# A fused decoder layer on one core: first queries from centred weights ahead of the norm, values added on TensorE, and a reordered front, junction and tail

## Chip, core and metric
The kernel runs on one core of one Trainium2 chip. The metric is the device time of one execution in microseconds. Three timed runs of the kernel before gave 149.05, 149.30 and 149.69 us, median 149.3. One further execution was profiled.

## What is computed
The layer is a decoder layer with a norm after each part, on `x` of 2 batches x 256 tokens x 128 channels, all in float32:

```
x = norm(x + self_attention(x))      # 16 heads of width 8; the attended axis has length 2
x = norm(x + cross_attention(x, ctx, mask))   # 16 heads, 256 queries, 512 keys per batch
x = norm(x + moe(x))                 # top 2 of 8 experts plus one shared, 128 -> 512 -> 128, gelu
norm(x) = (x - mean(x)) / sqrt(var(x) + 1e-5)
```

The self attention sees the two batches as its sequence of length two, so each head has two scores per token, and its softmax is a comparison of two numbers. Cross attention is the large part: scores of 256 x 512 for each of 32 head and batch pairs, with one mask for all. The norms have no weights.

## The kernel before
The whole program is one function, `decoder_layer`, with one hand-written instruction list for each engine. Nothing is scheduled for the author: each engine runs its own list in order, and a `wait_ge` on a semaphore holds back everything behind it on that engine.

**Front (0 to about 24 us).** SyncE issues the input DMAs in one fixed order (L337 to L347). TensorE first runs `WARM` matmuls on a zero tile (L774), then projects the self-attention queries of batch 0 (`queries(0)`, L811, into bank 0, the bias ahead of it by `self_bias`, L805), the difference of the two keys (L848) and the values (L855). `self_product`, `self_scores`, `self_probs` and `self_values` on VectorE (L1217 to L1241) make the attended tile `att`; `tiles_t` (L783) transposes it on TensorE, ScalarE copies it back with the value bias (L647), and `product` (L792) projects it with `out_w` into bank 3. There `x` and the output bias already stand (L864). `norm` (L1243) takes mean and variance, GpSimd raises the variance to the power -0.5 (`inv_sqrt`, L458), and `norm_end` (L1264) writes the normed tile `x1`. `x1` is transposed again (L783), copied by ScalarE (L575) and projected by `wq` into bank 4 (L792). That is `q0`, the cross-attention queries of batch 0.

**Parts of float32 numbers.** The cross-attention scores are made of bf16 matmuls: queries and keys are split into three bf16 parts each. The first four heads' query parts are made by ScalarE and VectorE (L661 to L667, L1296 to L1300), the others' by GpSimd (`split_q0`). `q_rows` (L799) transposes the query parts of one pair of heads. Keys come from `keys(b)` (L816), one matmul of 512 columns; then `key_part(j, b)` on ScalarE (L566) takes part j out of PSUM, and `key_rest(j, b)` on TensorE (L835) subtracts it in PSUM, so that the next part can be taken: the three parts of one batch go back and forth between the two engines. Parts of head pairs 0 and 1 are put into rows by `head_rows` (L830) and `take_head` (L626); all others go out to DRAM (`store_heads`, L355, one DMA after the third part) and come back as rows of `kx` (`head_rows` on SyncE, L363, 12 DMAs a batch). `mask_bias` on GpSimd (L449) makes an additive mask, `mask_tiles` (L824) and `take_mask` (L621) turn it.

**Cross attention (about 19 to 83 us).** Step r, 0 to 15, is one pair of heads of one batch. `scores(r, q)` (L921) makes two tiles of 128 queries x 512 keys in banks 7, 0, 1; `row_max(r, q)` (L1311) on VectorE adds the mask and takes each row's maximum; GpSimd splits the maximum (L482, L483); `turn_negmax(r)` (L799) transposes it; `scores_t(r, j)` (L942, L950) makes the scores the other way round with mask and maximum included; ScalarE takes the exponential (L695); `values` (L965) multiplies by the context values, which `context_values(b)` (L1026) has made. Lists such as `v_after_t1` and `a_after_t0` put the other tiles (output projection of batch 1, its norm, its queries) between these steps. `v_tiles` and `a_tiles` number the PSUM tiles, and a matmul waits until the tile three or four before it is free.

**Experts (about 83 to 141 us).** 36 steps, each with `up(s)` (L1090), gelu on ScalarE (L600), a high part (L610 or L1462), a low part on VectorE (`hidden_low`, L1472), and `down(s)` (L1114). `accumulate` and `accumulate_end` (L1423 to L1454) add an expert's result. Small products share bank 6 (`turn`) in the order of `turns`; `between` says after which step they come. At the start, `up(1)` waits for all tiles that VectorE reads. At step 2 VectorE makes the second residual and its statistics (`add_residual`, L1278, L1246); `x2_t1` on TensorE waits for that norm. At step 32 VectorE makes the statistics of the finished batch 0 (L1246).

## Time and profile before

| | |
|---|---|
| median of three timed runs | 149.3 us (149.05 to 149.69) |
| the profiled execution's own time | 148.34 us |
| its span, first to last instruction | 146.5 us |
| TensorE matmuls, busy | 133.5 us (91% of the span) |
| VectorE, ScalarE, GpSimd, busy | 111.1, 109.6, 60.0 us |
| share of TensorE in the chain that ended last | 70% |

A timeline row gives the start from the span's first instruction, the duration, the engine, the line of the kernel, what is written and read, the shape and the count; rows that touch are merged, and a bracket gives the idle time ahead of the row and who ended it. PE is TensorE, PEld its weight loads, DVE VectorE, ACT ScalarE, POOL GpSimd, SPq the issuing of DMAs by SyncE. A float32 matmul is recorded as two rows, and a merged row of several matmuls includes about 0.17 us of the last one's way to PSUM.

### The profile page before, as it was taken

The numbers are of one execution on the slowest core, as the hardware profiler recorded it, in microseconds if no ns is written. First come the engines' busy times: TensorE is split into PE (matmuls) and PEld (weight loads), VectorE is DVE, ScalarE is ACT, GpSimd is POOL, SyncE is SP. The second block draws the span as 40 slices with busy tenths as digits, with TensorE's granted clock in tenths as the row PEclk, the third lists the DMA queues.
The fourth block names the chain that finished last, engine by engine and source line by source line (L and its number), as shares of the span: only waits on it lengthen the run. The fifth ranks groups of instructions, "written<-read, shape, count | busy, mean of one in ns | idle before, by whom it ended". The sixth has DMA issues, their size and how long they took to land.

```text
span 146.5 us, 3444 instructions
## 1 busy us (share of the span) xinstructions
PE 133.5 (91%) x1112; PEld 84.9 (58%) x1114; DVE 111.1 (76%) x328; ACT 109.6 (75%) x218; POOL 60.0 (41%) x107
## 2 busy tenths in 40 slices
PE   7997978879999999999989899799999999999940
PEld 6764563424333333334334469799788888899920
DVE  6283779896798888887995275779988878777783
ACT  0525887895979698969869977887898798999700
POOL 8547771174849949694966800201000000000201
PEclk9999999999999999999999999999999999999997
DMA  3970446726220542534231000430035000000002
GB/s 95 254 273 6 137 128 186 211 69 167 61 71 9 145 139 76 145 86 134 72 88 60 2 0 5 156 134 0 0 106 185 2 0 0 0 4 4 0 0 72
DMA packets 10339, 12.02 MB, mean 82 GB/s; under 512 B 2817, under 2 KB 6610, under 8 KB 10322
## 3 DMA queue, kind: packets, MB, share of 16 engines
q1 hardware_dynamic: 9458, 11.73, 27.7%
q10 hardware_dynamic: 864, 0.08, 0.4%
q8 instruction: 9, 0.15, 0.4%
q14 instruction: 8, 0.07, 0.1%
HBM read 10.48 MB, written 1.06 MB: 79 GB/s over the span
## 4 chain that ended last, share of the span: by engine, by line
PE 70%; DVE 8%; issue 8%; DMA 4%; POOL 4%; ACT 2%; SPq 1%; POOLq 1%; DVEq 0%; ACTq 0%
PE bank L1090 16%; PE bank L1114 14%; PE bank L965 11%; PE bank L942 6%; PE bank L950 6%; PE bank L921 4%; DMA region_p<-ctx_w 4%; PE bank L799 4%; DVE region_j L1311 3%; PE bank L792 2%; POOL rstd L458 2%; PE bank L783 2%; PE bank L983 1%; DVE stats L1246 1%; POOL x L532 1%
## 5 line engine op out<-in xcount | busy, mean ns | idle before, releaser
L1311 DVE CUSTOM_DVE_ANT_0 region_j<-bank,mbias 128x512 bf16<-128x512 f32 x64 | 41.5, 688 | 8.0 <-PE bank L921 7.3
L695 ACT ACTIVATE region_p<-bank 128x512 f32<-128x512 f32 x64 | 34.8, 598 | 7.5 <-PE bank L950 7.0
L1090 PE MATMUL bank<-x_parts,split 128*128 128x256 f32 (+1 forms) x156 | 31.8, 329 | 0.6 <-DVE region_x L1320 0.6
L1114 PE MATMUL bank<-h_parts,split 128*128 128x256 f32 (+1 forms) x156 | 31.1, 325 | 0.6 <-DVE h_parts L1472 0.6
L458 POOL TENSOR_TENSOR rstd<-vare,row 128x2 f32<-128x2 f32 x6 | 5.0, 832 | 52.1 <-DVE vare L1257 52.0
L1090 PEld LDWEIGHTS bank<-x_parts,split 128*128 128x128 f32 x156 | 23.7, 189 | 4.0 <-issue 0.8
L1114 PEld LDWEIGHTS bank<-h_parts,split 128*128 128x128 f32 x156 | 23.8, 190 | 3.4 <-DVE h_parts L1472 1.0
L474 POOL TENSOR_TENSOR split<-raw,split 128x512 fp32r<-128x512 f32 x18 | 22.8, 1273 | 1.0 <-ACT split L583 0.7
L965 PE MATMUL bank<-region_p,vx 128*16 128x256 f32 x256 | 19.3, 383 | 0.3
L600 ACT ACTIVATE region_m<-bank,col 128x256 f32<-128x256 f32 (+1 forms) x26 | 13.6, 554 | 3.9 <-PE bank L1090 3.0
L1472 DVE TENSOR_TENSOR h_parts<-region_p,h_parts 128x512 fp32r<-128x512 f32 x18 | 12.4, 689 | 5.0 <-ACT h_parts L610 4.8
L1472 DVE TENSOR_TENSOR h_parts<-region_m,h_parts 128x512 fp32r<-128x512 f32 x18 | 12.3, 688 | 2.4 <-ACT h_parts L610 1.9
L600 ACT ACTIVATE region_p<-bank,col 128x256 f32<-128x256 f32 (+1 forms) x26 | 13.6, 552 | 0.8 <-PE bank L1090 0.6
L921 PE MATMUL bank<-kx,qx_t 64*128 64x512 bf16 x64 | 12.3, 378 | 1.9 <-DVE rowmax L1311 1.6
L942 PE MATMUL bank<-mbias_t,ident_b 64*64 64x512 bf16 x64 | 12.9, 399 | 0.4 <-ACT region_p L695 0.2
L942 PE MATMUL bank<-region_m,ident_b 64*64 64x512 bf16 x64 | 12.9, 400 | 0.0
L950 PE MATMUL bank<-qm_t,kx 64*128 64x256 bf16 x128 | 12.5, 274 | 0.0
L610 ACT ACTIVATE h_parts<-region_p 128x512 fp32r<-128x512 f32 x18 | 11.4, 632 | 0.8
L482 POOL CAST qx<-rowmax 128x4 bf16<-128x4 f32 x16 | 3.3, 204 | 16.9 <-DVE rowmax L1311 16.3
L799 PEld LDWEIGHTS bank<-ident_b,qx 128*128 128x128 bf16 x64 | 3.7, 97 | 8.6 <-POOL qx L483 4.4
L965 PEld LDWEIGHTS bank<-region_p,vx 128*16 128x16 f32 x256 | 4.8, 94 | 6.4 <-issue 3.6
L942 PEld LDWEIGHTS bank<-mbias_t,ident_b 64*64 64x64 bf16 x64 | 3.5, 103 | 8.5 <-ACT region_p L695 6.2
(176 smaller groups left out, 201.0 us busy)
## 6 DMA issues: line engine op xcount, KB each, us to landing
raw<-w SPq DMA_DIRECT2D x18, 256.0 KB, 2.7
region_p<-weights SPq DMA_DIRECT2D x8, 256.0 KB, 3.8
heads<-region_p SPq DMA_DIRECT2D x2, 384.0 KB, 3.2
kx<-heads SPq DMA_DIRECT2D x12, 64.0 KB
region_p<-ctx_w SPq DMA_DIRECT2D x1, 640.0 KB, 6.2
kx<-heads SPq DMA_DIRECT2D x12, 48.0 KB
region_m<-mask SPq DMA_DIRECT2D x1, 512.0 KB, 7.0
region_x<-x_t_w SPq DMA_DIRECT2D x1, 256.0 KB, 2.6
```

Source lines behind the costliest of these rows:

```text
L474: pool.tensor_tensor(w_low[m], raw_of(m), w_high[m].bitcast(F32), ALU.subtract).then_inc(wl_ready, 1)
L600: act.activation(hs(s)[:, k * w:(k + 1) * w], bank[s % 4][:, k * w:(k + 1) * w], ACT.Gelu, bias=col[:, at_:at_ + 1]).then_inc(gelu_done, 1)
L610: act.activation(h_high[:, s % SLOTS, :], hs(s), ACT.Copy).then_inc(high_by_a, 1)
L695: act.activation(pt[:, (2 * r + s) % (2 * GH), 512 * j:512 * j + 512], a_bank(("T", r, j, s))[:, :], ACT.Exp, scale=HEAD_SCALE).then_inc(a ...
L921: pe.matmul(v_bank(("S", r, q, s))[:, :], qx_t[half, a, q * P:(q + 1) * P], kx[half, b, a, :], start=True, stop=True).then_inc(v_full, 1)
L942: pe.matmul(a_bank(("T", r, j, s))[keys_k, :], ident_b[rows_k, rows_k], (mbias_s if s else mbias_t)[rows_k, 2 * j:2 * j + 2, :].rearrange( ...
L950: mm = pe.matmul(a_bank(("T", r, j, s))[:, k * S:(k + 1) * S], kx[half, b, a, keys:keys + P], qm_t[half, r % 2, :], start=False, stop=(k = ...
L965: mm = pe.matmul(bank[6][32 * g:32 * g + VROWS, 0:S], vx[:, b * KT + k, GH * a + g, :], pt[:, (GH * i + g) % (2 * GH), k * S:(k + 1) * S], ...
L1090: mm = pe.matmul(bank[s % 4][:, cols], lhs[2 * o][:, w], rhs[:, b:b + n, :].rearrange("p b n -> p (b n)"), start=(k == 0), stop=(k == 2))
L1114: mm = pe.matmul(down_bank(g)[:, 0:width], lhs[2 * o + 1][:, (hc + i) * P:(hc + i + 1) * P], rhs[:, s % SLOTS, i * width:(i + 1) * width], ...
L1311: dve.tensor_tensor_reduce(junk[:, n % 4, :], v_bank(("S", r, q, s))[:, :], mbias[:, q, :], 1.0, LOWEST, ALU.add, ALU.max, rowmax[:, 2 * b ...
L1472: dve.tensor_tensor(h_low[:, s % SLOTS, :], hs(s), h_high[:, s % SLOTS, :].bitcast(F32), ALU.subtract).then_inc(low_ready, 1)
```

## The change
- `WARM` goes from 20 to 34, and the first exponential table is asked for by a one-column exponential ahead of the data.
- Bias products of the self attention come behind the weights' matmuls instead of ahead of them.
- ctx and its weights are loaded by four DMAs instead of one, of which only the key weights and batch 0 come early; `wq` has its own DMA; two small DMAs on ScalarE's queue are issued later.
- The self-attention values of batch 0 are made in turned form on TensorE, and the weighed difference is added there; VectorE's addition for batch 0 goes.
- `wq` is centred by a matmul with (identity - 1/128). The residual itself is copied, turned and multiplied by the centred weights while its norm is being worked out; VectorE then scales each row by `rstd` and adds the bias. `norm_end` for batch 0 comes at step 2.
- The second half of the mask bias moves from GpSimd to VectorE. The self-attention work of batch 1 moves: product and scores ahead of the norm, probabilities behind the queries, values between the row maxima of steps 0 and 1.
- On TensorE, `head_rows(1)`, `mask_tiles(1)` and `keys(1)` move behind the first score matmuls.
- Key parts are stored by three DMAs a batch, each as soon as its part is there, and read back by six DMAs instead of twelve.
- `up(1)` waits only for the tiles of its own bank. The second residual comes ahead of `hidden_low(2)`. The statistics of the finished batch 0 move from step 32 to step 34, and the last but one accumulation behind the last `hidden_low`.

The diff, cut to its core:

```diff
-KPART = (0, 1, 2, 0, 1, 0)
+KRUNS = ((0, 3), (3, 2), (5, 1))
 SPLIT = 4
 AHEAD = 4
...
-    sp.dma_start(cw[:, :], ctx_w).then_inc(in_cw, 16)
+    sp.dma_start(cw[:, B * SK:B * SK + P], ctx_w[:, B * SK:B * SK + P]).then_inc(in_cw, 16)
     sp.dma_start(col[:, 0:2 * P], cols[:, 0:2 * P]).then_inc(in_col, 16)
     sp.dma_start(msk[:, :, :], mask).then_inc(in_mask, 16)
     sp.dma_start(row[:, ROW["out_b"][0]:ROW["bv"][0]], rows[:, ROW["out_b"][0]:ROW["bv"][0]]).then_inc(in_out_b, 16)
-
-    by_head = heads.rearrange("(a s) d j (u n) -> s (j u) d a n", s=2, u=2)
+
+    by_part = heads.rearrange("h d j n -> (h d j n)")[0:H * 3 * D * SK]
+    by_part = by_part.rearrange("(h j d n) -> h j d n", h=H, j=3, d=D)
+    by_pair = by_part.rearrange("(a s) j d n -> s (j d) a n", s=2)

     def store_heads(b):
...
+            sp.dma_start(by_part[:, j, :, half], kparts[:, j, half]).then_inc(heads_done, 16)

     def head_rows(b):
-        sp.wait_ge(heads_done, 16 * (b + 1))
+        sp.wait_ge(heads_done, 16 * 3 * (b + 1))
         sp.wait_ge(kx_base[b], 1)
-        for c in range(PARTS):
+        for c, n in KRUNS:
             for s in range(2):
                 first, at_ = 0 if b else 2, TROWS * s + 2 + D * c
-                sp.dma_start(kx[at_:at_ + D, b, first:PAIRS, :].bitcast(F32),
-                             by_head[s, KPART[c]][:, first:PAIRS, b * SK // 2:(b + 1) * SK // 2])\
+                sp.dma_start(kx[at_:at_ + n * D, b, first:PAIRS, :].bitcast(F32),
+                             by_pair[s, 0:n * D, first:PAIRS, b * SK // 2:(b + 1) * SK // 2])\
                     .then_inc(kx_rows[b], 16)

...
-    def mask_bias(half):
-        keys = slice(half * SK // 2, (half + 1) * SK // 2)
-        pool.tensor_scalar(mbias[:, :, keys], msk[:, :, keys], 0.0, NEG, ALU.is_equal, ALU.mult)\
-            .then_inc(mbias_ready, 1)
-
-    pool.wait_ge(in_mask, 16)
-    mask_bias(0)
-
     def inv_sqrt(k, t0):
...
+    pool.tensor_scalar(mbias[:, :, keys], msk[:, :, keys], 0.0, NEG, ALU.is_equal, ALU.mult)\
+        .then_inc(mbias_by_g, 1)
     pool.wait_ge(in_row, 16)
     inv_sqrt(1, 0)
-    mask_bias(1)
     pool.wait_ge(in_x, 16)
     pool.wait_ge(in_out_b, 16)
     pool.tensor_tensor(xtok[:, :, :], xtok[:, :, :], rw("out_b").unsqueeze(1).broadcast_to([P, QT, P]), ALU.add)\
...
-            pool.wait_ge(turn_full, full("x1_t0"))
+            pool.wait_ge(x1_ready, 1)
...
     act.wait_ge(in_ob, 16)
     act.wait_ge(in_xt, 16)
     act.activation(x_ob, xw[:, PROJ_W:PROJ_W + S], ACT.Identity, bias=ob_col[:, :]).then_inc(xob_ready, 1)
+    column(vb_col, "in_b", 2 * P, 3 * P, in_vb)
     take_self(0)
+    column(bv_col, "bv", 0, P, in_bv)
     self_exp(0)
     act.wait_ge(in_bk, 16)
     key_part(0, 0)
+    take_self(1)
     act.wait_ge(in_vb, 16)
     act.wait_ge(turn_full, full("att_t0"))
     act.activation(att_t[:, 0:S], turn[:, 0:S], ACT.Identity, bias=vb_col[:, :]).then_inc(turn_free, 1)
     key_part(1, 0)
+    self_exp(1)
     key_part(2, 0)
-    take_self(1)
+    take("x1_t0", x1_t[:, 0:S], turn[:, 0:S])
+    take_mask(0)
     act.wait_ge(kx_base[0], 1)
     act.wait_ge(pads, 10)
-    take_head(0)
-    take_mask(0)
-    take("x1_t0", x1_t[:, 0:S], turn[:, 0:S])
-    self_exp(1)
-    take_head(1)
-
-    q0 = bank[4][:, 0:S]
-    act.wait_ge(turn_full, full("q0"))
-    act.activation(q_part(0, first_heads), by_tile(q0, first_heads), ACT.Copy).then_inc(q_high, 1)
     act.wait_ge(q_high, 1)
     for c in (1, 2):
         act.activation(q_part(c, first_heads), q_part(0, first_heads), ACT.Copy).then_inc(qx_by_a, 1)
+    take_head(0)
     act.wait_ge(q_mid, 1)
     act.activation(q_part(4, first_heads), q_part(3, first_heads), ACT.Copy).then_inc(qx_by_a, 1)
-    act.activation(qf[:, 0, 0:QT * (H - SPLIT) * D].rearrange("p (t h d) -> p t h d", t=QT, d=D),
-                   by_tile(q0, more_heads), ACT.Copy).then_inc(rest_ready, 1)
     take_queries(0, bank[3], 1)
-    take_queries(1, bank[1], 1)
-    key_part(0, 1)
+    take_queries(1, bank[4], 1)
+    take_head(1)
     take_mask(1)
...
     take_context(0)
+    key_part(0, 1)
+    take_context(1)
     key_part(1, 1)
-    take_context(1)
...
                   stop=(j == 1), skip_group_check=True).then_inc(kt_ready, 1)

+    pe.wait_ge(in_xt, 16)
+    pe.wait_ge(in_w, 16)
+    for q in range(QT):
+        at_ = PROJ_W + q * P
     pe.wait_ge(pads, 1)
     pe.wait_ge(in_bias, 16)
-    self_bias(bank[0], rw("in_b")[0:1, 0:P])
-    pe.wait_ge(bias_ready, 1)
-    self_bias(bank[1], gap_bias[0:1, :])
-    pe.wait_ge(in_xt, 16)
-    pe.wait_ge(in_w, 16)
-    queries(0)
+    last_bias(bank[0], rw("in_b")[0:1, 0:P]).then_inc(sq_ready, 1)
     pe.wait_ge(xd_ready, 1)
     for q in range(QT):
-        mm = pe.matmul(bank[1][:, q * P:(q + 1) * P], xd[:, q * P:(q + 1) * P], xw[:, P:2 * P],
-                       start=False, stop=True, skip_group_check=True)
-    mm.then_inc(sk_ready, 1)
+        pe.matmul(bank[1][:, q * P:(q + 1) * P], xd[:, q * P:(q + 1) * P], xw[:, P:2 * P],
+                  start=(q == 0), stop=False, skip_group_check=True)
+    pe.wait_ge(bias_ready, 1)
+    last_bias(bank[1], gap_bias[0:1, :]).then_inc(sk_ready, 1)
     pe.wait_ge(in_wv, 16)
     for k in range(2):
...
-    pe.wait_ge(att_ready, 1)
-    tiles_t(turn, att, 0).then_inc(turn_full, 1)
+    queries(1)
+    pe.matmul(turn[:, 0:S], xw[:, 3 * P:PROJ_W], xw[:, PROJ_W:PROJ_W + S],
+              start=True, stop=False, skip_group_check=True)
+    pe.wait_ge(vd_weighed, 1)
+    for q in range(QT):
+        mm = pe.matmul(turn[:, q * P:(q + 1) * P], prod[:, 0, q * P:(q + 1) * P], ident,
+                       start=False, stop=True, skip_group_check=True)
+    mm.then_inc(turn_full, 1)
     pe.wait_ge(ident_ready, 1)
     key_rest(0, 0)
     pe.wait_ge(turn_free, full("att_t0"))
     product(bank[3], att_t[:, 0:S], cl("out_w"), P, True).then_inc(out_w0_full, 1)
+    pe.wait_ge(in_wq, 16)
+    pe.wait_ge(centre_ready, 1)
+    pe.matmul(bank[5][:, 0:P], centre[:, :], cl("wq"), start=True, stop=True).then_inc(wq_full, 1)
     key_rest(1, 0)
-    queries(1)
+    pe.wait_ge(res_ready, 1)
+    tiles_t(turn, res, 0).then_inc(turn_full, 1)
+    pe.wait_ge(ident_ready, 2)
+    pe.wait_ge(wq_ready, 1)
+    mask_tiles(0)
+    pe.wait_ge(kd1_ready, 1)
+    pe.wait_ge(turn_free, full("x1_t0"))
+    product(bank[1], x1_t[:, 0:S], wq_centred[:, :], P).then_inc(q0_full, 1)

     pe.wait_ge(sel_ready, 6)
     pe.wait_ge(kpart_ready, key_no(2, 0))
     pe.wait_ge(sq_taken, 1)
     head_rows(0)
-    pe.wait_ge(in_out_b, 16)
-    bias_row(bank[4], "bq")
-    pe.wait_ge(ident_ready, 2)
-    mask_tiles(0)
-
-    pe.wait_ge(x1_ready, 1)
-    tiles_t(turn, x1, 0).then_inc(turn_full, 1)
-    head_rows(1)
-    pe.wait_ge(in_col_b, 16)
-    pe.wait_ge(turn_free, full("x1_t0"))
-    product(bank[4], x1_t[:, 0:S], cl("wq"), P, True).then_inc(turn_full, 1)
-    keys(1)
-    pe.wait_ge(mt_taken, 1)
-    mask_tiles(1)
-
-    pe.wait_ge(head_taken, 2)
     pe.wait_ge(sq_taken, 2)
+    pe.wait_ge(head_taken, 1)
+    pe.wait_ge(var_ready, 1)
     pe.wait_ge(q_high, 1)
     pe.wait_ge(q_mid, 1)
     pe.wait_ge(qx_by_a, 3)
     pe.wait_ge(qx_by_v, 1)
     q_rows(bank[3], 0, 0, 1).then_inc(qt_ready, 1)
-    pe.wait_ge(kd1_ready, 1)
-    q_rows(bank[1], 0, 1, 1).then_inc(qt_ready, 1)
+    q_rows(bank[4], 0, 1, 1).then_inc(qt_ready, 1)
...
     scores(0, 0)
-    pe.wait_ge(att_ready, 2)
+    head_rows(1)
+    pe.wait_ge(mt_taken, 1)
+    mask_tiles(1)
+    pe.wait_ge(qt_taken, 2)
+    pe.wait_ge(rest_ready, 2)
+    scores(0, 1)
+    pe.wait_ge(in_wv2, 16)
     context_values(0)
-    pe.wait_ge(qt_taken, 2)
-    scores(0, 1)
+    pe.wait_ge(in_cw1, 16)
+    pe.wait_ge(head_taken, 2)
+    keys(1)
+    scores(1, 0)
     key_rest(0, 1)
+    pe.wait_ge(att_ready, 1)
     context_values(1)
-    scores(1, 0)
     key_rest(1, 1)
     pe.wait_ge(v_taken, 1)
     turn_negmax(0)
@@ -1043,8 +1059,6 @@
     q_rows(bank[5], 0, 2, 2).then_inc(qt_ready, 1)
     scores(1, 1)
-    pe.wait_ge(turn_free, full("q0"))
-    pe.wait_ge(rest_ready, 1)
...
+    pe.wait_ge(v_free, last_of(0))
     up(0)
     for_vector(v_after_t1[LAST - 1])
-    pe.wait_ge(v_free, len(v_tiles))
+    pe.wait_ge(v_free, last_of(1))
     up(1)
     turn_other("o7")
+    pe.wait_ge(v_free, len(v_tiles))
     pe.wait_ge(comb_ready, 1)
...
+    def key_gap():
+        dve.wait_ge(in_rel, 16)
+        link(dve.tensor_tensor(rel_gap[:, 0:2 * D], rel_all[:, D:3 * D], rel_all[:, 0:2 * D], ALU.subtract))
+        link(dve.tensor_tensor(rel_gap[:, 2 * D:3 * D], rel_gap[:, 0:D], rel_gap[:, D:2 * D], ALU.subtract))
...
     self_product(0)
     self_scores(0)
+    key_gap()
     self_probs(0)
     self_values(0)
     other_keys()
+    dve.wait_ge(in_col, 16)
+    dve.tensor_scalar(centre[:, :], ident, 1.0 / P, None, ALU.subtract).then_inc(centre_ready, 1)
+    self_product(1)
+    self_scores(1)
     dve.wait_ge(out_w0_full, 1)
+    dve.tensor_copy(of_batch(res, 0), in_tiles(bank[3])).then_inc(res_ready, 1)
+    dve.wait_ge(wq_full, 1)
+    dve.tensor_copy(wq_centred[:, :], bank[5][:, 0:P]).then_inc(wq_ready, 1)
     norm(0, in_tiles(bank[3]))
-    self_product(1)
-    norm_end(1, 0, x1, x1_ready, in_tiles(bank[3]))
-    self_scores(1)
-    self_probs(1)
-
-    q0, rest = bank[4][:, 0:S], qf[:, 1, 0:QT * SPLIT * D].rearrange("p (t h d) -> p t h d", t=QT, d=D)
+    dve.wait_ge(in_mask, 16)
+    keys = slice(SK // 2, SK)
+    dve.tensor_scalar(mbias[:, :, keys], msk[:, :, keys], 0.0, NEG, ALU.is_equal, ALU.mult).then_inc(mbias_by_v, 1)
+
...
+    for t in range(QT):
+        dve.scalar_tensor_tensor(q_first[:, t, :], q0[:, t, 0:SPLIT * D], rstd[:, t:t + 1], rw("bq")[:, 0:SPLIT * D],
+                                 ALU.mult, ALU.add).then_inc(q_first_ready, 1)
+    dve.wait_ge(q_first_ready, 2)
+    dve.tensor_copy(q_part(0, first_heads), first).then_inc(q_high, 1)
     dve.wait_ge(q_high, 1)
-    dve.tensor_tensor(rest, by_tile(q0, first_heads), q_part(0, first_heads), ALU.subtract).then_inc(turn_free, 1)
-    dve.wait_ge(turn_free, full("q0"))
+    link(dve.tensor_tensor(rest, first, q_part(0, first_heads), ALU.subtract))
     dve.tensor_copy(q_part(3, first_heads), rest).then_inc(q_mid, 1)
     dve.wait_ge(q_mid, 1)
     dve.tensor_tensor(q_part(5, first_heads), rest, q_part(3, first_heads), ALU.subtract).then_inc(qx_by_v, 1)
-    self_values(1)
+    for t in range(QT):
+        dve.scalar_tensor_tensor(qf[:, 0, t * n:(t + 1) * n], q0[:, t, SPLIT * D:], rstd[:, t:t + 1],
+                                 rw("bq")[:, SPLIT * D:], ALU.mult, ALU.add).then_inc(rest_ready, 1)
+    self_probs(1)
...
-    dve.wait_ge(mbias_ready, 2)
+    dve.wait_ge(mbias_by_v, 1)
+    dve.wait_ge(mbias_by_g, 1)
     for r in range(2):
         for q in range(QT):
             row_max(r, q)
+        if r == 0:
+            self_values(1)
...
+        if r == 2:
+            norm_end(1, 0, x1, x1_ready, of_batch(res, 0))
...
-        if s == TOTAL - 1:
-            accumulate(FINAL - 1)
+        if s == 2:
+            dve.wait_ge(turn_full, full("wo1"))
+            add_residual(1, turn, of_batch(x1, 1), turn_free, full("wo1"))
         hidden_low(s)
         if s in ended_at:
             accumulate_end(ended_at[s])
...
-        if s == 2:
-            dve.wait_ge(turn_full, full("wo1"))
-            add_residual(1, turn, of_batch(x1, 1), turn_free, full("wo1"))
...
-        if s == THIRD + 4:
+        if s == TOTAL - 2:
             dve.wait_ge(turn_full, full("fin0"))
             norm(0, in_tiles(turn))
+    accumulate(FINAL - 1)
     accumulate_end(FINAL - 1)
     accumulate(FINAL)
```

## Rows read from the trace of the kernel before

**Rows 1.** Busy time by stretch: us busy and instructions per engine, granted clock, DMA share, GB/s
```profile
0.00:24.00 24.00, 20.77 (x122) 14.43 (x124) 14.97 (x49) 12.56 (x28) 15.19 (x36) 1.00 0.49 148
...
24.00:33.00 9.00, 7.54 (x72) 3.23 (x74) 8.29 (x31) 8.15 (x18) 3.62 (x10) 1.00 0.59 160
...
33.00:40.00 7.00, 7.00 (x84) 2.67 (x76) 4.90 (x17) 5.15 (x13) 4.84 (x8) 1.00 0.47 119
```

**Rows 2.** Timeline of TensorE's matmuls, first 12 us: start, us, line, operands, count
```profile
0.97 2.32 PE L775 MATMUL bank<-ident_b 128*128 128x128 bf16 x20 [0.97 <-DVE ident_b L1190]
...
5.22 1.22 PE L811 MATMUL bank<-region_x 128*128 128x128 f32 x4
...
8.77 1.12 PE L816 MATMUL bank<-region_p 128*128 128x512 f32 x2 [0.15 <-DMA region_p<-ctx_w]
...
9.73 0.61 PE L864 MATMUL bank<-col,region_p 128*128 128x128 f32 x4
...
10.89 0.44 PE L783 MATMUL bank<-col,region_p 128*128 128x128 f32 x2
```

**Rows 3.** The load of the query and key weights, in the timeline
```profile
1.55 0.42 SPq L339 DMA_DIRECT2D region_x<-x_t_w  x1
```

**Rows 4.** The same load in the list of DMA issues: KB, us to landing
```profile
region_x<-x_t_w SPq DMA_DIRECT2D x1, 128.0 KB, 3.3
```

**Rows 5.** Timeline, from the first output projection to the first score matmul
```profile
12.70 0.49 DVE L1246 BATCH_NORM_STATS2 stats<-bank 128x6 f32<-128x128 f32 x2 [1.74 <-PE bank L792]
...
13.75 0.81 PE L830 MATMUL bank<-region_p,region_j 128*128 128x512 bf16 x3 [0.38 <-issue]
...
13.83 0.72 POOL L458 TENSOR_TENSOR rstd<-vare,row 128x2 f32<-128x2 f32 x1 [0.89 <-DVE vare L1257]
...
17.28 0.22 ACT L661 ACTIVATE qx<-bank 128x64 bf16<-128x64 f32 x1
...
19.35 0.39 PE L921 MATMUL bank<-kx,qx_t 64*128 64x512 bf16 x2 [0.36 <-ACT qx_t L631]
```

**Rows 6.** Timeline of VectorE beside a GpSimd operation, at 71 us
```profile
71.06 1.27 POOL L474 TENSOR_TENSOR split<-raw,split 128x512 fp32r<-128x512 f32 x1
...
71.55 0.81 DVE L1257 TENSOR_SCALAR vare<-mv 128x2 f32<-128x2 f32 x1
```

**Rows 7.** Timeline, up to the second pair of score matmuls of head pair 1
```profile
21.31 1.05 PE L1026 MATMUL bank<-region_p 128*128 128x128 f32 x8 [0.16 <-DVE rowmax L1311]
...
21.51 0.69 ACT L566 ACTIVATE region_p<-bank,bk_col 128x512 bf16<-128x512 f32 x1
...
22.40 0.60 ACT L676 ACTIVATE vx<-bank 128x512 f32<-128x512 f32 x1 [0.20 <-PE bank L1026]
...
23.65 0.39 PE L921 MATMUL bank<-kx,qx_t 64*128 64x512 bf16 x2
```

**Rows 8.** Timeline, where the attention ends and the experts begin
```profile
84.40 0.98 PE L1090 MATMUL bank<-x_parts,split 128*128 128x256 f32 x6 [0.56 <-DVE region_x L1320]
...
90.16 0.68 PE L792 MATMUL bank<-col,region_t 128*128 128x128 f32 x4
...
91.18 0.42 DVE L1278 TENSOR_TENSOR res<-bank,x 128x256 f32<-128x256 f32 x1
...
94.53 0.41 PE L783 MATMUL bank<-col,region_n 128*128 128x128 f32 x2 [0.82 <-DVE region_n L1264]
```

**Rows 9.** Timeline of ScalarE and VectorE, the last steps
```profile
134.61 0.63 ACT L610 ACTIVATE h_parts<-region_m 128x512 fp32r<-128x512 f32 x1
...
136.12 0.49 DVE L1246 BATCH_NORM_STATS2 stats<-bank 128x6 f32<-128x128 f32 x2 [1.19 <-PE bank L1151]
...
137.01 0.69 DVE L1472 TENSOR_TENSOR h_parts<-region_m,h_parts 128x512 fp32r<-128x512 f32 x1
...
139.57 0.68 DVE L1472 TENSOR_TENSOR h_parts<-region_p,h_parts 128x512 fp32r<-128x512 f32 x1
...
140.84 0.61 DVE L1430 SCALAR_TENSOR_TENSOR region_m<-bank,b_col,region_m 128x128 f32<-128x128 f32 x2 [0.26 <-PE bank L1114]
```

More of the change, by code:

```diff
@@ L43 @@
 LOWEST = -3.0e38
-WARM = 20
+WARM = 34
 SPLIT = 4
@@ L625, in take_head @@
                 act.wait_ge(head_ready, a + 1)
[L626 removed]
+                act.activation(kx[:, 0, a, :], bank[(0, 6)[a]][:, :], ACT.Identity, bias=neg_rows[:, :])\
                     .then_inc(head_taken, 1)
@@ L806, in self_bias, with last_bias @@
                           start=True, stop=False, skip_group_check=True)
+            def last_bias(dst, src):
+                return pe.matmul(dst[:, 0:S], one[0:1, :], src.unsqueeze(1).broadcast_to([1, QT, P]),
+                                 start=False, stop=True, skip_group_check=True)
             def queries(t):
```

87 lines of the change are left out of this document (53 added, 34 removed).

## The prediction

> **What bounds the kernel now.** I read the chain of waits first: 70% of it is TensorE, so the question is where TensorE waits. Busy time by stretch answers it [rows 1]: from 33 us on TensorE is busy all 7.00 of 7 us; from 24 to 33 it is busy 7.54 of 9, and VectorE (8.29) and ScalarE (8.15) set the pace; before 24 it is busy 20.77 of 24, much of it with fills and with slow matmuls. Whatever shortens the first 24 us moves the rest forward, if nothing in 24 to 33 takes it back; two further gaps stand at 84 to 94 us and behind 136 us. Then the timelines of these three places.
>
> In the front the clock is read from matmul lengths, since the granted clock column says 1.00 throughout [rows 1]. Four records of the query projection take 1.22 us at 5.22, four of the same size 0.61 at 9.73 [rows 2]: 1.2 GHz, then 2.4. From 5.22 to 8.8 it had run almost without a gap; ahead of that the 20 fills end at 3.3, and two bias products and waits for data follow.
>
> The profiled execution took 148.34 us, its span 146.5, so 1.84 lie around it. The median of the runs, 149.3, is 0.96 above. I add terms to 148.34 and come back to that 0.96 at the end. 0.5% of this kernel (0.75 us) is about what a measurement can tell from no change.
>
> **Part 1, up to the first output projection.** 14 more fills at 2.32/20 = 0.116 us end at about 4.6, just ahead of the query weights, issued at 1.55 and landed 3.3 later, at 4.86 [rows 2 to 4]. I take the clock as up by about 5.4. At 2.4 GHz four 128-column records take 0.44 back to back (0.61 less 0.17 of drain), a 256-column bias as much, a 512-column key matmul 0.87. From 4.86 TensorE now has queries 0.44, bias 0.44, key difference 0.44, bias 0.44, values 0.88, keys 0.87, x 0.44, bias 0.44, second queries 0.44, values in turned form 0.44, weighed values 0.44: 5.7, so 10.56, plus 0.17 drain, plus 0.25 for the half us at the low clock: 11.0. Before, the turned tile was there at 10.89 + 0.44 = 11.33 [rows 2]. So -0.35. VectorE's addition, which goes, is worth little, because TensorE's own queue is now the limit: two things were put ahead of the weighed values. ctx no longer holds the keys: 320 KB ahead of them instead of 640, whose landing was awaited until 8.77 [rows 2]. Ends: -0.95 if weights come earlier and no record is slow; +1.2 if all is slow until 8 us, since four bias and query products now stand behind the weights.
>
> **Part 2, from the projection to the first score matmul.** Before: 12.70 (statistics) to 19.35, 6.65 us [rows 5]. Now VectorE copies the residual and the centred weights first, +0.7 (a 128x256 addition takes 0.42 [rows 8]); from statistics to power is 1.13, the power 0.72 [rows 5], which gives rstd 2.55 after the projection. Turning the residual, ScalarE's copy and the product are done by 2.1, so they are hidden behind the power. Two scaled halves (0.35) and the cast (0.2) end at 3.2; before, the high part ended at 17.28 + 0.22, 4.8 after [rows 5]. Then one thing is worse: ScalarE does `take_head(0)`, 0.69, between the second and third part copies (its length is that of the key part in [rows 7]). First score matmul at 5.4. The second half of the mask bias is the operation without a row on VectorE. It took GpSimd long; on VectorE a 128x512 operation of one row takes 0.4 to 0.7. It stands in the 0.9 in which the power is awaited, so nothing, if the two don't disturb each other. They can: a variance of 128x2 took VectorE 0.81 while a GpSimd operation of 1.27 ran [rows 6]. I charge 0.2, between 0 and 0.7. So 5.6 against 6.65: -1.05, ends -1.3 and -0.4.
>
> The Trainium skill (SBUF — State Buffer, "Who interferes with whom") says that VectorE in a two-port mode and GpSimd lock each other out of a shared port for a whole instruction. By that rule the mask bias and the power would stand one behind the other, the upper end of that term.
>
> **Part 3, from the first score matmul to `scores(1, 1)`, the part that I trust least to be harmless.** Before, 19.35 to 23.65, 4.3 us [rows 5, 7], because `head_rows(1)`, `mask_tiles(1)` and `keys(1)` were done. Now they stand in between, TensorE's list being: scores 0.3, head rows 0.65 (0.81 less drain [rows 5]), mask tiles 0.25, scores 0.25, context values 0.95, keys 0.87. That is 3.3. Then the key parts of batch 1 go back and forth with almost nothing left beside them: drain 0.17, `key_part(0, 1)` 0.69, `key_rest` 0.25, context values 0.95 + 0.17, `take_context(1)` 0.60, `key_part(1, 1)` 0.69 less 0.1, `key_rest` 0.25 [rows 7]. In ScalarE's list `key_part(1, 1)` now stands behind `take_context(1)`; before it stood ahead. With a gap of some 0.04 at each of four hand-overs this is 3.8 more, and `turn_negmax`, `q_rows` 0.3 behind: 7.4. So +3.1. VectorE has four maxima, `self_values(1)` and two more to do meanwhile and then stands waiting: the values of batch 1 cost nothing, and would cost their two operations of 0.42 each if the key parts didn't hold the scores back. Ends: +1.0, TensorE's work alone (5.3) if all the ScalarE steps were hidden; +3.4.
>
> Behind this, step 0 and step 1 are the same chain as before: maxima, negated maximum, residual, GpSimd's norm of batch 1. It runs through with the same delay until TensorE is full at 33 us. `norm_end` for batch 0, 0.7 at step 2, falls where VectorE has 2 us in 7 to spare [rows 1]: nothing; without that cover 0.7. The stores: the third part's DMA is a third as large, and six issues fewer stand in SyncE's queue; the rows are wanted at step 2, later than before. Nothing.
>
> **Part 4, into the experts.** `up(1)` started at 84.40, held by the last tile, which lies in another bank, with 0.56 of idle ahead [rows 8]: -0.55, as bank 1's last reader is long done. The residual waited behind `hidden_low(2)` until 91.18, with its product there at 90.16 + 0.68 = 90.84: -0.3. But then `hidden_low(2)` and `hidden_low(3)` both stand between its statistics and its `norm_end`, and only 0.2 of it is left. TensorE waited for that norm until 94.53, 0.82 of idle [rows 8]. Together -0.75, ends -0.2 and -0.85.
>
> **Part 5, the end.** The statistics at 136.12 kept `hidden_low(33)` until 137.01, though its high part was there at 134.61 + 0.63 = 135.24 and VectorE stood idle, and a chain of VectorE operations hung on it until `hidden_low(35)` at 139.57 and the last accumulation at 140.84 [rows 9]. Now low(33) at 135.3, low(34) at 136.7 when ScalarE has its high part, then 0.4 accumulation, 0.9 statistics, low(35) at 138.6, accumulations 1.4: 140.0. -0.85, ends -0.4 and -0.95. The power for batch 0 ends well before its use at 142.
>
> **Sum.** -0.35 -1.05 +3.1 -0.75 -0.85 = +0.1: 148.4 by the profiled execution, 149.4 by the median. The front gains 1.4 and Part 3 spends twice that. One thing more: the timed runs were 0.7 to 1.35 longer than the profiled one. Part of it may be a clock that rose later than in the profile, which the longer fills would cure. I give that half of 0.96: -0.5. **Forecast 148.9.**
>
> **Rivals.** *A: the key parts cost little.* If ScalarE's steps slip under the maxima, because the first scores come earlier than I think or VectorE really is the limit up to 24 us (it is busy 8.29 of 9 just behind [rows 1]), Part 3 is +1.0 instead of +3.1: 146.8. Against it: the order in both lists leaves nothing beside them. Anything between is possible, 147.5 above all.
>
> *B: the fills don't bring the clock up.* Place: the eleven products from 4.86 on. If they run at 1.2 GHz until 8 us, as before, each us costs half a us: 3.1/2 = 1.55 instead of 0.25, and the gain for the median is gone too: 148.9 + 1.3 + 0.5 = 150.7, slower. It decides from a rise at about 7 us on. For it: before, biases ran while weights were awaited, and now nothing does. Against it: 0.97 to 4.6 is now without a gap.
>
> *C: the gains behind 83 us are not had.* ScalarE (its table, gelu) takes the place of both waits: Parts 4 and 5 -0.6 instead of -1.6: 149.9, no difference to be told. For it: gelu and most high parts are ScalarE's, one after the other. Against it: the idle in [rows 8] is put down to VectorE both times.
>
> **How the numbers follow.** Forecast 0.45, within 148.1 to 149.7; A 0.27; B 0.16; C 0.12. The range leaves out the far ends of A and B: 146.9 to 150.4. Faster by over 0.5% means below 148.55: A wholly, 0.27, and a third of the forecast's own range, 0.15: 0.42. Slower means above 150.05: B, 0.16, and a little of C and of the forecast, 0.05: 0.21. No change 0.37.
>
> **What would show it.** Right: projection records of 128 columns at about 0.27 us each by 6 us; turned tile near 11; first score matmul near 17.9; a wait of TensorE for ScalarE's L566 of 0.7, and one of over 1 us ahead of the second `key_rest`; `scores(1, 1)` near 25; TensorE full from then on; the last accumulation 1.6 us less behind it than before. Wrong: no such waits (A); products of twice the length after 6 us (B); TensorE idle for gelu at 84 to 95 (C).

## The result, and the profile after

The changed kernel takes **150.56 us** (median of 4 runs, 149.86 to 150.78) against 149.38 before on the same chip (149.05 to 149.69): a ratio of **1.007** (1.0035 to 1.0104), slower by 1.2 us between the medians. Its profiled execution took 149.86 us with a span of 148.0, 1.5 more than the span before. Single executions of the changed kernel (154.40) and of several versions with 34 fills below lie some 2 to 4 us above their median, e6 (3 of 11) and the profiled one of e8 (150.51 for 146.63) among them, while none of the kernel before does, and they are left out of the ratios.

Five events of both traces, in us from the span's start, show where the 1.5 come from:

| event | before | after | moved by |
|---|---|---|---|
| turned attended tile in PSUM | 11.33 | 11.38 | +0.05 |
| first score matmul | 19.35 | 18.30 | -1.05 |
| `scores(1, 1)` | 23.65 | 27.08 | +3.43 |
| x2 of batch 1 turned | 94.53 | 96.78 | +2.25 |
| last accumulation | 140.84 | 142.63 | +1.79 |

So the front is 1.05 faster up to the first scores, the next stretch gives back 4.48, and junction and tail win 1.18 and 0.46. The last store is issued 1.79 later too and lands 0.3 sooner behind its issue. The last two rows of the table, in the trace of the changed kernel:

```profile
96.78 0.41 PE L788 MATMUL bank<-col,region_n 128*128 128x128 f32 x2 [0.53 <-DVE region_n L1286]
...
142.63 0.61 DVE L1476 SCALAR_TENSOR_TENSOR region_m<-bank,b_col,region_m 128x128 f32<-128x128 f32 x2
```

Busy time by stretch of the changed kernel, in the columns of [rows 1]:

```profile
0.00:24.00 24.00, 19.38 (x120) 13.08 (x122) 15.66 (x53) 10.59 (x23) 13.29 (x35) 0.93 0.52 148
24.00:33.00 9.00, 6.71 (x61) 3.73 (x61) 5.62 (x21) 6.45 (x14) 0.84 (x4) 1.00 0.49 131
33.00:40.00 7.00, 6.35 (x65) 2.54 (x66) 6.07 (x22) 5.29 (x13) 4.40 (x8) 1.00 0.76 150
```

Between 24 and 33 us every engine is less busy than before (TensorE's weight loads aside), VectorE 5.62 for 8.29: a chain of waits from engine to engine, not a busy engine, sets the pace. And the granted clock is 0.93 ahead of 24 us, where it was 1.00. The page shows in which slices (of 3.7 us):

```profile
PEclk9999869999999999999999999999999999999998
```

The slices from 14.8 to 22.2 us are low. The timeline of TensorE has the stretch (the second key product, between 24.10 and 26.65, has no row in this trace):

```profile
14.82 0.81 PE L835 MATMUL bank<-region_p,sel 128*128 128x512 bf16 x3
17.45 0.59 PE L800 MATMUL bank<-ident_b,qx 128*128 128x128 bf16 x4 [1.82 <-ACT qx L672]
18.30 0.61 PE L929 MATMUL bank<-kx,qx_t 64*128 64x512 bf16 x2 [0.26 <-ACT qx_t L640]
18.84 1.46 PE L835 MATMUL bank<-region_p,sel 128*128 128x512 bf16 x3
20.09 0.63 PE L829 MATMUL bank<-ident_b,mbias 128*128 128x128 bf16 x4
20.66 0.48 PE L929 MATMUL bank<-kx,qx_t 64*128 64x512 bf16 x2
21.07 1.16 PE L1034 MATMUL bank<-region_p 128*128 128x128 f32 x8
22.07 1.02 PE L821 MATMUL bank<-region_p 128*128 128x512 f32 x2
23.02 0.39 PE L929 MATMUL bank<-kx,qx_t 64*128 64x512 bf16 x2
23.87 0.39 PE L840 MATMUL bank<-region_p,ident_n 128*128 128x512 bf16 x1 [0.46 <-ACT region_p L575]
24.10 1.05 PE L1034 MATMUL bank<-region_p 128*128 128x128 f32 x8
26.65 0.50 PE L800 MATMUL bank<-ident_b,qx 128*128 128x128 bf16 x6 [1.49 <-ACT region_p L575]
27.08 0.39 PE L929 MATMUL bank<-kx,qx_t 64*128 64x512 bf16 x2
```

Three head-row matmuls take 0.81 us at 14.82 and 1.46 at 18.84; two score matmuls 0.61 instead of 0.39. Between the two, TensorE had waited 1.82 us for ScalarE's copies of the first queries. So the clock fell from 2.4 to 1.2 GHz with that wait, and the head rows, the mask tiles and the scores, which the change had put behind it, paid. The second feature is the wait of 1.49 for `key_part(1, 1)` (L575). ScalarE shows why:

```profile
20.34 0.69 ACT L635 ACTIVATE kx<-bank,neg_rows 128x512 bf16<-128x512 f32 x1 [1.82 <-PE bank L835]
...
23.13 0.69 ACT L575 ACTIVATE region_p<-bank,bk_col 128x512 bf16<-128x512 f32 x1 [0.26 <-PE bank L821]
25.19 0.60 ACT L680 ACTIVATE vx<-bank 128x512 f32<-128x512 f32 x1 [1.37 <-PE bank L1034]
25.68 0.68 ACT L575 ACTIVATE region_p<-bank,bk_col 128x512 bf16<-128x512 f32 x1
```

`key_part(1, 1)` had its operand from 24.3 on (23.87 + 0.39), but stood in ScalarE's list behind the copy of the context values (L680), which waited 1.37 for TensorE.

In the front, TensorE's queue and VectorE's weighed values (L1255), which it was to add:

```profile
4.27 0.68 PE L847 MATMUL bank<-region_x 128*128 128x128 f32 x4
4.88 0.69 PE L810 MATMUL bank<-row,one 1*128 1x256 f32 x2
5.51 0.71 PE L854 MATMUL bank<-region_x,region_p 128*128 128x128 f32 x4
...
10.77 0.61 PE L879 MATMUL bank<-col,region_p 128*128 128x128 f32 x4
```

```profile
9.52 0.42 DVE L1255 TENSOR_TENSOR region_p<-bank,region_n 128x256 f32<-128x256 f32 x1
```

The weighed values are there at 9.94; TensorE comes to them at 10.77, without a wait. At the junction the gap of [rows 8] ahead of the second expert step is gone; this is the start of step 0 and step 1:

```profile
86.00 0.98 PE L1104 MATMUL bank<-x_parts,split 128*128 128x256 f32 x6
86.96 0.96 PE L1104 MATMUL bank<-x_parts,split 128*128 128x256 f32 x6
```

### The profile page after: what moved, and what is told of

Read it like the earlier page. It is cut to its first block, busy times and chain, and to the rows that moved or that the text cites. A ratio compares the mean times of both kernels' runs of the same rounds, so it can differ in the third digit from the quotient of the medians.

```text
span 148.0 us, 3487 instructions
## 1 busy us (share of the span) xinstructions
PE 133.4 (90%) x1130; PEld 84.9 (57%) x1132; DVE 113.1 (76%) x337; ACT 109.1 (74%) x217; POOL 58.2 (39%) x106
## 4 chain that ended last, share of the span: by engine, by line
PE 76%; DVE 7%; issue 6%; ACT 5%; POOL 3%; POOLq 1%; DVEq 0%; ACTq 0%
PE bank L1104 16%; PE bank L1128 14%; PE bank L973 11%; PE bank L950 6%; PE bank L958 6%; PE bank L929 5%; PE bank L800 4%; PE bank L780 2%; DVE region_j L1352 2%; PE bank L793 2%; POOL rstd L464 2%; PE bank L991 1%; PE bank L1034 1%; DVE stats L1268 1%; PE bank L788 1%
## 5 line engine op out<-in xcount | busy, mean ns | idle before, releaser
L800 PE MATMUL bank<-ident_b,qx 128*128 128x128 bf16 x64 | 7.6, 227 | 3.7 <-ACT qx L672 1.8
```

Of the source, the lines that this page charges most:

```text
L800: mm = pe.matmul(dst[:, (QT * k + q) * P:(QT * k + q + 1) * P], qx[:, 2 * b + q, 2 * (a + k):2 * (a + k) + 2, :], ident_b[:, :], start=Tru ...
```

## The experiments

Ratios are to the kernel before on the same chip. Times between two events of one trace are compared as well, since they don't depend on when the clock came up ahead of them.

**The order of the key parts (e1).** The changed kernel, ScalarE's list alone:

```diff
             key_part(0, 1)
-            take_context(1)
             key_part(1, 1)
+            take_context(1)
```

> The kernel after, with one line of ScalarE's list moved: the second key part of batch 1 ahead of the second context copy. Theory S (the key parts' way back and forth between TensorE and ScalarE is what the stretch ahead of the second score pair costs): the second key_rest starts when the context values end, near 25.1 us instead of 26.4, and all behind it comes 1.2 to 1.3 us earlier, 149.3 us. Theory K (the low clock after TensorE's idle costs it): the order of the copies matters for 0.2 at most, 150.4. Theory M (VectorE's maxima set the pace): no change, 150.5.

Ratio 0.9987 (0.9951 to 1.0024), as theory S said. The second key product comes without a wait:

```profile
25.20 0.39 PE L840 MATMUL bank<-region_p,ident_n 128*128 128x512 bf16 x1
25.43 0.50 PE L800 MATMUL bank<-ident_b,qx 128*128 128x128 bf16 x6
25.86 0.39 PE L929 MATMUL bank<-kx,qx_t 64*128 64x512 bf16 x2
```

From the first score matmul (18.44) to `scores(1, 1)` it is 7.42 us for 8.78: 1.36 us are this one order. The head rows still take 1.46.

**Fills in the wait (e3).** The changed kernel with 8 fills of TensorE behind the first head rows, where it waited 1.82 us:

```diff
             head_rows(0)
+            keep_clock(8, bank[6])
```

> The kernel after, with 8 matmuls on the identity, whose result nobody reads, in the 1.8 us in which TensorE waits for the query parts. Theory K: no row of the first scores and head rows is longer than before (0.39 and 0.81 instead of 0.61 and 1.46), and 1.0 to 1.2 us is won, 149.4. Theory S alone: the clock is a side matter, because ScalarE's copies are awaited, 150.2 to 150.5.

```profile
16.21 1.95 PE L784 MATMUL bank<-col 128*128 128x128 f32 x16
...
18.95 0.39 PE L930 MATMUL bank<-kx,qx_t 64*128 64x512 bf16 x2 [0.36 <-ACT qx_t L640]
19.27 0.82 PE L835 MATMUL bank<-region_p,sel 128*128 128x512 bf16 x3
```

Ratio 1.0014 (0.9988 to 1.0039). From the first to the third pair of scores (22.64) it is 3.69 us; without fills 4.72 (18.30 to 23.02). Here the head rows take 0.82, as theory K said. So the fall of the clock costs 1.03 us here, and filling TensorE's idle time prevents it.

**Work in place of fills (e2).** Keys, head rows and mask tiles of the second pair go into that wait, the second query rows into another bank; ScalarE's list is changed to suit.

```diff
             head_rows(0)
...
+            keys(1)
+            head_rows(1)
...
+            mask_tiles(1)
...
             scores(0, 0)
-            head_rows(1)
...
-            mask_tiles(1)
...
             scores(0, 1)
...
             context_values(0)
...
-            keys(1)
-            scores(1, 0)
             key_rest(0, 1)
...
+            scores(1, 0)
```

> The kernel after, with the keys of batch 1, the head rows of pair 1 and the second mask tiles put back ahead of the first score matmuls, into the 1.8 us in which TensorE waits for the query parts, and with the key parts in the order of the kernel before. Theory S: scores(1, 1) near 23 instead of 27.1, all of it passed on, 146.2 to 146.9 us, below both kernels. Theory K: the gap is filled too, so the clock stays up and 1.1 of it comes from that; the run alone can't part the two, the run with fills can. Theory M: VectorE still has 4.6 us between first maximum and scores(1, 1), so at best 1 us is won, 149.5.

Ratio **0.9908** (0.9871 to 0.9944). First scores to `scores(1, 1)` is 5.63 us (18.66 to 24.29), against 4.30 before and 8.78 after. Theory S was right in kind and too high in size: it had `scores(1, 1)` near 23 and at most 146.9 us, and it was 24.29 and 147.56. Theory M, at best 1 us won, fell. Of the 3.15 us taken away, e1 and e3 account for 1.36 and 1.03 if the effects add, which leaves 0.76 for the work itself. Two waits are left:

```profile
20.08 0.39 PE L935 MATMUL bank<-kx,qx_t 64*128 64x512 bf16 x2 [1.03 <-DVE rowmax L1353]
...
22.65 1.16 PE L1040 MATMUL bank<-region_p 128*128 128x128 f32 x8 [0.55 <-DVE region_p L1263]
```

**VectorE's values of the second half earlier (e8).** As e2, and `self_values(1)` from behind the first four row maxima to behind `self_probs(1)`.

> The same version with VectorE's self values of the second half (0.84 us) right behind the self probabilities, where VectorE waited 0.9 us for the first scores, in place of behind the first four row maxima. Theory: these four maxima and then the second batch's context values on TensorE (0.55 us idle for it) come earlier, scores(1,1) by 0.5 to 0.9 us and the whole by about as much: ratio 0.985. Rival: the row maxima are then bound by the scores' matmuls and ScalarE's key parts (which stand behind the context copies), scores(1,1) moves by under 0.2 us, the ratio stays at 0.991.

Ratio **0.9823** (0.9785 to 0.986). The wait of 0.55 is gone, and first scores to `scores(1, 1)` is 5.02 (22.75 to 27.77); e11 below, with the clock up early, has 4.98 (19.32 to 24.30). So VectorE's order cost 0.6 of e2's 5.63.

**Fills ahead of the weights (e4, e6).** The changed kernel with `WARM` 20 in place of 34, and the kernel before with 34 in place of 20.

> The kernel after, with 20 fills instead of 34. If the fills bring the clock up (rival B of the prediction the other way round): the projections from 4.3 us on take twice their length up to about 8 us, the turned attended tile comes 1.3 to 1.9 us later, 151.9 to 152.4. If the clock came up for another reason: 150.5.

> The kernel before with 34 fills ahead of its first matmul in place of 20. Theory: in before's order the first operand comes long after the fills, so the longer row of fills costs nothing, gives nothing: within 0.3 us of before, first real matmul at the same time, granted clock as before. Rival (the fills are what TensorE's clock in the front hangs on, in any order): then the front differs, and the odd executions some us above the others would become fewer. If fills delay the first matmul, it is slower by what they end later, up to 1 us.

e4: ratio 1.0356 (1.0315 to 1.0396), 154.34 us where at most 152.4 was expected. The fills end at 3.2, TensorE is idle for 1.09 us until the query weights land, and its products run at 1.2 GHz up to about 12 us, not 8, so the turned tile is at 15.06:

```profile
9.96 1.06 PE L862 MATMUL bank<-region_x,region_p 128*128 128x128 f32 x4
```

This run changes two things, the number of fills and the idle time behind them, and can't part them. e6: 0.9966 (0.9929 to 1.0003). There the clock is up at 4.3, and the turned tile comes no earlier for it:

```profile
6.95 0.61 PE L855 MATMUL bank<-region_x,region_p 128*128 128x128 f32 x4
8.80 1.13 PE L816 MATMUL bank<-region_p 128*128 128x512 f32 x2 [1.24 <-DMA region_p<-ctx_w]
...
10.93 0.44 PE L783 MATMUL bank<-col,region_p 128*128 128x128 f32 x2
```

TensorE waits 1.24 us for the context weights and turns the tile at 10.93, for 10.89 in [rows 2]. In the old order the low clock was hidden under that load; in the new one nothing hides it.

**Values ahead of the second self queries (e7).** As e2; TensorE adds the weighed values ahead of `self_bias` and `queries(1)`, and ScalarE takes the second queries behind the attended tile.

> The version with keys, head rows and mask tiles of the second pair in the gap, and besides the added values ahead of the second half of the scores of the self part on TensorE, since the trace showed their operand ready at 9.94 us and TensorE reaching them at 10.77. Theory (Part 1 missed because the added values stood behind TensorE's own queue): the turned attended tile comes 0.6 to 0.8 us earlier, the first score matmul as much, the whole 0.5 to 0.8 us faster than the version without it (147.56 against before 148.79 there, so 0.985). Rival: the bound is elsewhere (ScalarE or VectorE around the statistics, then the product's matmuls), so the tile moves earlier by under 0.3 us and the time stays at 0.991.

Ratio 0.9958 (0.9926 to 0.9989). Its interval meets that of e2, so it is not shown to be worse than e2, only not better as the theory had it. The tile is turned at 10.78 us, for 11.84 in e2; 0.67 of this is the reordering, as the first keys (L821, 7.83 for 8.22) came earlier as well. But VectorE:

```profile
12.72 0.42 DVE L1239 TENSOR_TENSOR region_p<-region_p 128x256 f32<-128x256 f32 x1 [1.80 <-ACT region_p L645]
13.18 0.42 DVE L1244 TENSOR_REDUCE region_n<-region_p 128x32 f32<-128x256 f32 x1
13.63 0.18 DVE L1245 TENSOR_SCALAR region_n<-region_n 128x32 f32<-128x32 f32 x1
13.73 0.17 DVE L1246 TENSOR_SCALAR region_n<-region_n 128x32 f32<-128x32 f32 x1
13.81 0.42 DVE L1316 COPY res<-bank 128x256 f32<-128x256 f32 x1
```

The second half's scores, which had run in VectorE's idle time, now stand ahead of the residual, which was in PSUM at 12.71 (12.10 + 0.61) and is read at 13.81 (in e2 at 13.21). The first scores come at 19.25, for 18.66. Behind them the clock falls in this execution (context values 2.05 for 1.16 us), which is a second loss: first scores to `scores(1, 1)` is 6.57 (19.25 to 25.82) for e2's 5.63. Both theories fell: the tile came early, and the wait moved to another engine's list.

**The mask bias on GpSimd (e11).** As e8, with the second half of the mask bias on GpSimd behind the first.

> Keys, head rows and mask tiles of the second pair in the gap, VectorE's self values early, and now the second half of the mask bias back on GpSimd, behind the first half, in the 3.5 us in which GpSimd waited for the variances. Theory (the mask bias on VectorE ran in time in which VectorE waited for the power, and cost only what the two did to each other): the power 0.04 shorter (0.72 in place of 0.76) and VectorE's start of the first queries at most 0.1 us earlier, so 0.982 as without this edit. Rival (the term of Part 2 that I charged 0.2, up to 0.7): the first score matmul comes 0.2 to 0.7 us earlier, 0.980 to 0.977. Against both: GpSimd's operation of 1.94 us now runs while VectorE multiplies and adds for the self part, and slows it.

Ratio 0.9811 (0.9765 to 0.9857). From the variances' start to the first queries it is 1.19 us (15.09 to 16.28), against 1.23 with the mask bias on VectorE (e2, 14.55 to 15.78): the disputed term is 0.04, by the power's 0.73 for 0.76. VectorE's 128x256 operations beside GpSimd's 3.94 us keep their lengths (0.41 to 0.43).

**All three lists together (e10, e12).** As e11, with the weighed values behind `self_bias` and ahead of `queries(1)`; on ScalarE the second queries behind the attended tile and the second exponential behind the mask copy; and VectorE's list reordered:

```diff
             self_product(1)
-            self_scores(1)
             dve.wait_ge(out_w0_full, 1)
...
             norm(0, in_tiles(bank[3]))
+            self_scores(1)
```

> The one before, and besides: the added values ahead of the second half of the self queries on TensorE, the second half's scores on VectorE behind the statistics instead of ahead of the residual, its exponentials on ScalarE behind the mask copy. In the earlier trial of the values alone the turned tile came 0.6 us earlier, but VectorE was then busy with the second half's scores from 12.72 to 13.81 and the residual's copy came no earlier. Theory (the front is a race of three queues, each edit alone only hands the wait on): turned tile at about 10.6, residual copy at 12.5 in place of 13.2, first score matmul 0.5 to 0.7 us earlier, ratio 0.978. Rival: the second half's scores now delay the first queries by as much as was won: the first score matmul moves by under 0.2 us, 0.982.

e12 moves `take_head(0)` ahead of ScalarE's copies of the high part as well.

> The one before, with ScalarE's head rows ahead of the copies of the first queries' high part instead of between the copies of high and middle part. Theory: ScalarE waits over 1 us for the high part, the head rows are in PSUM by then and fill that wait, and the middle copy comes 0.3 us earlier, and with it the query rows and first scores: 0.002 less than the one before. Rival: head rows end too late and push the high copies back as much: no difference within 0.1 us, or 0.001 slower.

e10: 0.9814 (0.977 to 0.9858); e12: **0.9792** (0.974 to 0.9845), 145.97 us against 148.99 for the kernel before and 150.45 for the changed one on that chip. By these intervals e8, e11, e10 and e12 can't be told apart. In the traces, the first keys (L821, or L822) to the first score matmul take 10.44 us in e2, 10.56 in e11, 9.94 in e10 and 9.84 in e12. So the reordering wins 0.6 us in this stretch; the medians don't show it (146.30 us for e10, 146.35 for e11). The head's move wins 0.1, where 0.3 was expected. TensorE's list is the limit by then, with its mask tiles ahead of the query rows and no wait between:

```profile
16.98 0.39 PE L830 MATMUL bank<-ident_b,mbias 128*128 128x128 bf16 x4
17.20 0.39 PE L801 MATMUL bank<-ident_b,qx 128*128 128x128 bf16 x4
17.95 0.39 PE L936 MATMUL bank<-kx,qx_t 64*128 64x512 bf16 x2 [0.36 <-ACT qx_t L641]
```

**Junction and tail alone (e5).** The kernel before with the edits of Parts 4 and 5 and nothing of the front.

> The kernel before with only the edits of Parts 4 and 5 of the prediction (first expert step not waiting for the other bank, turned router column without the wait, residual, low part and last accumulations at new places). Theory: what the changed kernel gained behind 83 us (1.1 us at the junction, 0.5 us in the end) came from these edits and not from the shifted front, so this kernel is 1.2 to 1.7 us faster than before, about 0.99. The prediction's own sizes say 1.6. Rival C (gains behind 83 us not had): no difference. In the trace up(0) to the second expert step's first matmul should shorten by about 0.8 us, the end by 0.5.

Ratio **0.9876** (0.9829 to 0.9923), span 144.7 for 146.5.

```profile
82.52 0.98 PE L1090 MATMUL bank<-x_parts,split 128*128 128x256 f32 x6
83.48 0.96 PE L1090 MATMUL bank<-x_parts,split 128*128 128x256 f32 x6
...
93.30 0.41 PE L783 MATMUL bank<-col,region_n 128*128 128x128 f32 x2 [0.53 <-DVE region_n L1268]
```

From the first expert step to x2 of batch 1 it is 10.78 us, as in the changed kernel (86.00 to 96.78), and 11.88 before: 1.10 from these edits. The tail wins 0.60 (93.30 to 139.01, for 94.53 to 140.84). The changed kernel's loss is thus all in the front: these edits alone are 1.8 us faster, and with the new front 1.2 slower.

**The changed kernel again (e9).**

> The changed kernel itself, beside the versions below on one chip. Theory: 1.007 of before as first measured (1.0035 to 1.0104), since back-only edits gain 1.8 us and the front loses 3.4. Rival (the first figure hung on that chip or on odd executions): within 0.3% of before. The row of matmuls behind TensorE's 1.8 us wait should again take 1.46 and 0.63 us, twice their length in the other kernels.

Ratio 1.0088 (1.005 to 1.0126), and the same 1.46 and 0.63 behind the same wait of 1.82. Its profiled execution took 150.51, nearer to the median than the first one's 149.86, and is 0.78 later at `scores(1, 1)`: the turned tile is at 11.94 instead of 11.38, because the first product is longer and starts later (4.61, 0.90 us), and the first to the third pair of scores takes 5.06 (18.75 to 23.81) for 4.72. By this execution Part 1 is +0.61, not +0.05, and the clock's fall costs 1.37 (5.06 less e3's 3.69). The fall is also seen to come a little behind the wait, not in it:

```profile
18.00 0.38 PE L800 MATMUL bank<-ident_b,qx 128*128 128x128 bf16 x4 [1.82 <-ACT qx L672]
18.75 0.61 PE L929 MATMUL bank<-kx,qx_t 64*128 64x512 bf16 x2 [0.36 <-ACT qx_t L640]
```

One of the ten executions kept its clock: mean granted clock 0.991 and 148.86 us, the nine others 0.976 to 0.978 and 150.28 to 151.28. Without any edit, then, the clock is worth about as much as e3 says.

## Why the prediction was wrong

Forecast 148.9 us, measured 150.56. Of the 1.66 that were missing, 1.38 are Part 3's and 0.48 the credit for the median; the other terms are off by up to 0.43 each and come to -0.2 together.

**Part 3 failed.** Its term was +3.1, with an upper end of +3.4; measured +4.48. The second half of its working held: from the third pair of scores to `scores(1, 1)` I had 4.1, and it was 4.06 (23.02 to 27.08), with both waits for L575 where they were said to be. e1 shows that 1.36 of it is the list order that I named. The first half, "that is 3.3", was 4.72. I costed TensorE's list at 2.4 GHz and didn't ask what TensorE does ahead of it: the three tasks moved behind the first scores had filled it before, and without them it stands idle for 1.82 us. e3 prices the clock's fall at 1.03 for this execution. The other 0.4 (3.69 for 3.3) are starts of records further apart than I took them, the mask tiles 0.43 for 0.25 above all. Rival A, that Part 3 costs +1.0, was wrong for this order; e2 and e8, with the work back in the gap, measure +1.33 and +0.72 (5.63 and 5.02 less 4.30).

**Part 1 missed its size.** -0.35 predicted, +0.05 measured. The limit was the one named, TensorE's own queue, and the clock was up at once, better than I had assumed. But the ten products ahead of the weighed values took 6.50 us (4.27 to 10.77) where my durations give 5.27. I took 0.44 for a product of 128 columns and for a bias; starts are mostly 0.54 to 0.64 apart. [Rows 2] had it: 9.73 to 10.89 are a product and the bias behind it, 1.16 for two. The start that came 0.59 earlier than assumed and the 0.25 for a low clock, not needed in this execution, hid 0.84 of the 1.23. In e9's execution, with the clock up later, they hid less, and Part 1 is +0.61.

**The credit for the median was not had.** I took off 0.5 for a clock that rises later in timed runs, which longer fills would cure. The changed kernel's median is 0.70 above its profiled execution, much as the 0.96 before. e6 can't decide it for the old order: its ratio is 0.5 us lower, with an interval that just reaches no change, while its trace turns the tile no earlier, since that time hung on a load. What did go with the time is the granted clock of an execution: 0.976 in the timed ones of the changed kernel, 0.986 in its profiled one. Without this credit the forecast would have been 149.4. With Part 3 at its measured size and the rest as predicted, 148.34 + 1.5 by the profiled execution is what came out: -0.35 - 1.05 + 4.48 - 0.75 - 0.85 = +1.48. That this meets the measured +1.5 is partly luck, since three more terms were off.

**Part 2 came out**, 5.55 for 5.6, the high part 3.21 behind the projection for 3.2. Of its 0.2 for the mask bias 0.04 were measured. The power starts at 14.41 while VectorE's mask bias runs from 14.17 to 14.59; the two overlap. By the rule of the Trainium skill (SBUF — State Buffer, "Who interferes with whom") they would follow one another if VectorE was in a two-port mode. They didn't: behind the mask bias the power would have ended at 15.31 (14.59 + 0.72), and it ended at 15.17. In which mode VectorE was, no run here tells.

**Part 4 was low, Part 5 high.** Part 4: -0.75 predicted, -1.18 measured, 1.10 of it from the first expert step on; the second step's start alone gave 0.79 (1.75 to 0.96) where I had counted the 0.56 of idle alone. Part 5: -0.85 predicted, -0.46 measured. VectorE's low parts came as worked out, the last at 138.70 when the shift of 2.25 is taken off, for 138.6. From there to the last accumulation I had 1.4; it is 1.68 (0.61 + 0.51 + 0.56).

**Rival B** did not decide the result, since the products ran at full clock from 4.3 us in the profiled execution and from about 5.4 in e9's. But what it feared was real. TensorE did run at 1.2 GHz in another place, behind 17 us, at a cost of 1.03 to 1.37 us. And in e8's profiled execution, with the same front, B's own case is seen:

```profile
12.69 1.06 PE L871 MATMUL bank<-col,region_p 128*128 128x128 f32 x4
```

These four records took 0.61 in the changed kernel. e4 shows that a late clock there costs more than I gave it: 4.0 us by the ratios (1.0356 less 1.0088), 3.2 by the spans (151.9 less 148.7), for products at 1.2 GHz until about 12 us, where I had 8. The working was also wrong on a row: it said that waits for data follow the 20 fills of the kernel before. Its trace has none until 8.62 us, and the clock was low for 7 us of matmuls without a gap:

```profile
3.22 1.22 PE L805 MATMUL bank<-row,one 1*128 1x256 f32 x2
...
7.09 1.06 PE L855 MATMUL bank<-region_x 128*128 128x128 f32 x4
7.94 0.68 PE L855 MATMUL bank<-region_x,region_p 128*128 128x128 f32 x4
```

So a row of fills without a gap was no sure ground for a clock that is up by 5.4. **Rival C** fell: e5.

## What to carry to other kernels

When work is moved from ahead of an event to behind it, look at what the engine does in the time that it leaves: if it then waits, the cost is the work, the idle time, and TensorE's clock for what follows. Take the distance between two starts from the trace, not the column count. When two engines hand a chain to and fro, write out all the lists that it passes through; one edit in one list (e7) moved the wait to another engine's list, and only the edits together (e10) made the stretch shorter, by 0.6 us in the trace. And take a second profile before a term is read off the first: two executions of one kernel (first and e9) put Part 1 at +0.05 and +0.61.
